# Attention: one ring of three PSUM banks in place of a ring of two and a bank for everything else

## What was changed

The bank of `misc` joins the ring, which then has three banks, and everything that was in either goes through it in order: maxima, values, q and k (`prep`), `fin`, `proj` and `rows`. `RingLayout` works out ahead of time which bank each use of a chunk gets: the bank used longest ago of those that are not held. `fin`, `proj` and `prep` hold their bank from the pair in which they are issued to the pair in which they are consumed. One semaphore counts what TensorE issued (`ring_mm`); each bank has its own for being free (`ring_free[i]`), in place of a common one and of `lo_done`, `ao_done` and `pj_done`. In the opening, the eight `prep` matmuls and the maxima go through the same ring. The number of maxima in each pair and the order of matmuls stay.

```diff
+BANKS = 3
+class RingLayout:
+    def __init__(self):
+        self.at, self.count, self.uses = {}, 0, [0] * BANKS
+        self.order, self.held = list(range(BANKS)), []
+    def put(self, what, hold=False, counted=True):
+        bank = [b for b in self.order if b not in self.held][0]
+        self.order.remove(bank)
+        self.order.append(bank)
+        self.uses[bank] += counted
+        self.at[what] = (self.count, bank, self.uses[bank])
+        self.count += 1
+        if hold:
+            self.held.append(bank)
+    def release(self, what):
+        if what in self.at:
+            self.held.remove(self.at[what][1])
+class RingCount:
+    def __init__(self):
+        self.mm, self.use = Tally(), [Tally(1) for _ in range(BANKS)]
+    def issued(self, lay, what):
+        return self.mm.value(lay.at[what][0] + 1)
+    def room(self, lay, what, counted=True):
+        return self.use[lay.at[what][1]].value(lay.at[what][2] - counted)
+    def freed(self, lay, what):
+        return self.use[lay.at[what][1]].value(lay.at[what][2])
...
-        S, A, O, M = pst("scores", [128, 4, CH]), pst("ring", [128, 2, CH]), pst("out_acc", [128, CH]), pst("misc", [128, CH])
+        S, A, O = pst("scores", [128, 4, CH]), pst("ring", [128, BANKS, CH]), pst("out_acc", [128, CH])
...
+        def layout(h, c, more, before):
+            lay = RingLayout()
+            for j, e in enumerate(ring(h, c, more)):
+                share = shares(e)
+                for what in share[0] + share[1]:
+                    lay.put(what)
+                if j == ROWS_AT and (c < LAST or prepped(h, more)):
+                    lay.put("rows", counted=False)
+                for what in share[2]:
+                    lay.put(what)
+                if before and j == FIN:
+                    lay.put("fin", hold=True)
+                if before and j == PROJ and before[0] == HEADS - 1:
+                    lay.put("proj", hold=True)
+                if j == PREP and prepped(h, more):
+                    lay.put("prep", hold=True)
+                for what in share[3]:
+                    lay.put(what)
+                for k, what in ((NUM, "fin"), (ADD, "proj"), (LO, "prep")):
+                    if j == k:
+                        lay.release(what)
+            return lay
...
-            def entry(what, nh, nc_):
+            def room(lay, what, counted=True):
+                pe.wait_ge(ring_free[lay.at[what][1]], rc.room(lay, what, counted))
+                return A[:, lay.at[what][1], :]
+            def entry(lay, what, nh, nc_):
                 kind, n = what
-                bank = A[:, rfr.n % 2, :]
-                pe.wait_ge(ring_free, rfr.next())
+                bank = room(lay, what)
...
-                        if j == PREP and prepped(h, more):
-                            if before:
-                                pe.wait_ge(ao_done, aod.value())
-                                if before[0] == HEADS - 1:
-                                    pe.wait_ge(pj_done, pjd.value())
-                            prep((h + 1) % HEADS, c)
+                        if j == PREP and prepped(h, more):
+                            prep(lay, "prep", (h + 1) % HEADS, c)
...
             for c in range(CPB):
-                if c > 0:
-                    pe.wait_ge(lo_done, lod.value())
-                prep(0, c)
+                prep(prologue, ("prep", c), 0, c)
```

More of the change, by code:

```diff
@@ L202, with advance, per @@
 ADDS = len(SUMMED) - 1
+BANKS = 3
[24 more added lines that the diff above has]
+        return self.use[lay.at[what][1]].value(lay.at[what][2])
+    def advance(self, lay):
+        self.mm.n += lay.count
+        for u, k in zip(self.use, lay.uses):
+            u.n += k
+    def per(self, lays):
+        return [(self.mm, sum(l.count for l in lays))] + [(u, sum(l.uses[b] for l in lays)) for b, u in enumerate(self.use)]
 def attention(nc, X, t):
@@ L221, in attention @@
         MC = sb("max_cols", [128, DT, 2], F16)
-        S, A, O, M = pst("scores", [128, 4, CH]), pst("ring", [128, 2, CH]), pst("out_acc", [128, CH]), pst("misc", [128, CH])
+        S, A, O = pst("scores", [128, 4, CH]), pst("ring", [128, BANKS, CH]), pst("out_acc", [128, CH])
         xb_ready, ready, primed, v_ready = sem("xb_ready"), sem("l0_ready"), sem("l0_primed"), sem("v_ready")
-        ring_mm, ring_free, prep_mm, hi_done, lo_done = sem("ring_mm"), sem("ring_free"), sem("prep_mm"), sem("hi_done"), sem("lo_done")
-        m_step, m_cols, m_rows, m_ready = sem("m_step"), sem("m_cols"), sem("m_rows"), sem("m_ready")
+        ring_mm, ring_free, hi_done = sem("ring_mm"), [sem(f"ring_free{i}") for i in range(BANKS)], sem("hi_done")
+        m_step, m_cols, m_ready = sem("m_step"), sem("m_cols"), sem("m_ready")
         b_mm, exp_done, pv_done, sum_done, o_copied = sem("b_mm"), sem("exp_done"), sem("pv_done"), sem("sum_done"), sem("o_copied")
-        fin_mm, ln_step, rs_done, ao_done = sem("fin_mm"), sem("ln_step"), sem("rs_done"), sem("ao_done")
-        pj_mm, pj_done = sem("pj_mm"), sem("pj_done")
+        ln_step, rs_done = sem("ln_step"), sem("rs_done")
         block = ctx.enter_context(nc.Block())
@@ L250, in ring @@
             return at
-        ringed = lambda h, c, more: sum(len(x) for x in ring(h, c, more))
         prepped = lambda h, more: h < HEADS - 1 or more
-        RING = sum(ringed(h, c, True) for h in range(HEADS) for c in range(CPB))
+        shares = lambda e: [e[0:1], e[1:2], e[2:3], e[3:]] if len(e) != 1 else [[], e, [], []]
+        def layout(h, c, more, before):
[20 more added lines that the diff above has]
+            return lay
+        lays = {(h, c, more): layout(h, c, more, (h - (c == 0), 0) if h + c > 0 else None) for h in range(HEADS) for c in range(CPB) for more in (True, False)}
+        tail, prologue = RingLayout(), RingLayout()
+        for what in ("fin", "proj"):
+            tail.put(what)
+        for what in [("v", g) for g in range(ET // 4)] + [("prep", c) for c in range(CPB)] + [("max", n) for n in range(ABLK)]:
+            prologue.put(what)
+        prologue.put("rows", counted=False)
+        lay_of = lambda h, c, more: lays[h, c if isinstance(c, int) else 1, more]
+        batch_lays = [lays[h, c, True] for h in range(HEADS) for c in range(CPB)] + [tail]
         CHUNKS = HEADS * CPB
@@ L302, in _ @@
         def _(dve):
-            for s, k in ((ring_free, 2), (exp_done, 2), (pv_done, 2 * SLOTS), (sum_done, ADDS), (o_copied, 1), (pj_done, 1), (primed, 1)):
+            for s, k in ((ring_free[0], 1), (ring_free[1], 1), (ring_free[2], 1), (exp_done, 2), (pv_done, 2 * SLOTS), (sum_done, ADDS), (o_copied, 1), (primed, 1)):
                 nc.vector.memset(M4[:, 0:1], 0.0).then_inc(s, k)
@@ L307, in _, with taken, entry @@
             dve.wait_ge(ready, 2)
-            rmm, rfr, ppm, hid = Tally(), Tally(2), Tally(), Tally()
-            ms, mr, rsd, pj, pv = Tally(), Tally(), Tally(), Tally(), Tally(2 * SLOTS)
-            def entry(what):
+            rc, hid = RingCount(), Tally()
+            ms, rsd, pv = Tally(), Tally(), Tally(2 * SLOTS)
+            def taken(lay, what):
+                dve.wait_ge(ring_mm, rc.issued(lay, what))
+                return A[:, lay.at[what][1], :], ring_free[lay.at[what][1]]
+            def entry(lay, what):
                 kind, n = what
-                bank = A[:, rmm.n % 2, :]
-                dve.wait_ge(ring_mm, rmm.next())
+                bank, free = taken(lay, what)
                 if kind == "max":
-                    nc.vector.reduce_max(M8[:, n % DT, n // DT:n // DT + 1], bank, AX.X).then_inc(ring_free, 1)
+                    nc.vector.reduce_max(M8[:, n % DT, n // DT:n // DT + 1], bank, AX.X).then_inc(free, 1)
                 else:
@@ L320, in entry, with split_low, row_max @@
                     nc.vector.tensor_copy(VS[:, 0:HEADS - 1, 4 * n:4 * n + 4, :].rearrange("p h t c -> p t h c"), quad[:, :, 0:HEADS - 1, :])
[L321 to L325, removed]
+                    nc.vector.tensor_copy(VN[:, 4 * n:4 * n + 4, :], quad[:, :, HEADS - 1, :]).then_inc(free, 1)
+            def split_low(lay, what, h, c):
+                bank, free = taken(lay, what)
                 dve.wait_ge(hi_done, hid.next())
                 qs, ks = QS[h % 2], KS[h % 2]
[L328 to L332, removed]
+                nc.vector.scalar_tensor_tensor(qs[64:96, cols(c)], bank[0:32], t.qk_b[0:32, h:h + 1], qs[0:32, cols(c)], ALU.add, ALU.subtract)
+                nc.vector.scalar_tensor_tensor(ks[32:64, cols(c)], bank[64:96], t.qk_b[64:96, h:h + 1], ks[64:96, cols(c)], ALU.add, ALU.subtract).then_inc(free, 1)
+            def row_max(lay, nh, nc_):
+                dve.wait_ge(ring_free[lay.at["max", ABLK - 1][1]], rc.freed(lay, ("max", ABLK - 1)))
                 nc.vector.reduce_max(M4[:], M8[:], AX.X).then_inc(m_step, 1)
@@ L337, in row_max, with finish @@
```

(155 more changed lines are left out.)

## What the kernel has to compute

```python
xn = group_norm(x, gn_w, gn_b)
qkv = einsum('oc,bchw->bohw', qkv_w, xn) + qkv_b       # reshaped to q, k, v: (B, 4, 32, 4096)
attn = einsum('bhcd,bhce->bhde', q, k) * C ** (-0.5)
attn = softmax(attn, axis=-1)
out = einsum('bhde,bhce->bhcd', attn, v)
out = einsum('oc,bchw->bohw', proj_w, out) + proj_b
return out + xn
```

## Baseline

| what | value |
| --- | --- |
| median of 3 runs | 7147.11 us (7140.6 to 7152.03) |
| profiled execution, its own time | 7151.72 us |
| profiled execution, its span | 7149.6 us |
| granted TensorE clock, mean of the span | 0.927 |
| attention (168 to 4400 us): TensorE / VectorE / ScalarE / GpSimd busy | 3839.53 / 3118.46 / 2635.99 / 3358.08 us of 4232 |
| granted clock in that stretch | 0.98 |
| before it (0 to 168 us): TensorE busy | 75.00 us |
| behind it (4400 to 7149 us): TensorE busy | 2045.15 us |

### Its profile

How to read it: one execution, slowest core, us unless ns; L and a number is a source line. 1 busy time by engine, 2 the same in 40 slices (tenths; PEclk the granted TensorE clock), 3 DMA queues, 4 the chain that set the end, 5 groups by cost and what they waited for, 6 DMA issues and landing times. The chain is left out here.

```text
span 7149.6 us, 91142 instructions
## 1 busy us (share of the span) xinstructions
PE 5959.7 (83%) x24908; PEld 1879.4 (26%) x24908; DVE 5474.4 (77%) x6692; ACT 4014.2 (56%) x4762; POOL 4837.9 (68%) x3306
## 2 busy tenths in 40 slices
PE   4999988999988999998899998578787787877756
PEld 1222222222222222222222222223232332333234
DVE  5777776777776777777777775599998999999965
ACT  2666655666655666656666665355555555555413
POOL 1888877878877887877778887065666656656622
PEclk7999999999999999999999999798888888888878
DMA  1000000000000000000000000033333333333301
GB/s 51 0 1 1 0 1 1 0 1 0 0 1 1 1 1 0 1 1 0 1 1 0 1 1 7 28 129 122 127 125 123 121 124 126 126 119 124 124 4 47
DMA packets 80468, 293.25 MB, mean 41 GB/s; under 512 B 6597, under 2 KB 8560, under 8 KB 79728
## 3 DMA queue, kind: packets, MB, share of 16 engines
q1 hardware_dynamic: 78844, 289.81, 11.6%
q10 hardware_dynamic: 1396, 0.70, 0.0%
HBM read 280.00 MB, written 10.49 MB: 41 GB/s over the span
## 5 line engine op out<-in xcount | busy, mean ns | idle before, releaser
L292 POOL TENSOR_TENSOR prob_sums<-prob_sums,probs 128x512 f32<-128x512 f32 x2560 | 3255.5, 1272 | 832.1 <-ACT probs L424 668.4
L317 DVE TENSOR_REDUCE block_max<-ring 128x1 f32<-128x512 f32 x4096 | 2621.3, 686 | 796.5 <-PE ring L456 788.0
L424 ACT ACTIVATE probs<-scores,qk_scale 128x1024 f32<-128x1024 f32 x2048 | 2215.6, 1112 | 1576.7 <-PE scores L478 1526.1
L456 PE MATMUL ring<-k_stack,q_stack 96*128 96x512 f16 x4096 | 1602.8, 392 | 348.5 <-DVE block_max L317 214.6
L1096 POOL TENSOR_TENSOR l_state_c<-l_state,l_bc_rows 128x1024 f32<-128x1024 f32 x512 | 1206.0, 2355 | 844.5 <-DVE l_state L1067 843.3
L492 PE MATMUL out_acc<-probs,v_tiles 128*32 128x512 f32 x8192 | 1491.5, 613 | 17.1 <-POOL prob_sums L292 17.0
L478 PE MATMUL scores<-q_stack,k_stack 98*128 (+1 forms) x4096 | 1415.4, 386 | 36.3 <-issue 9.6
L884 PE MATMUL l_y_acc<-l_state_c,l_ident 128*128 128x512 f32 x2048 | 1101.4, 675 | 293.4 <-POOL l_state_c L1096 293.3
L493 PE MATMUL out_acc<-probs,ones_sq 128*1 128x512 f32 x2560 | 1326.6, 600 | 0.0
L1067 DVE TENSOR_TENSOR_SCAN l_state<-l_decay,l_h_in 128x1024 f32<-128x1024 f32 x512 | 1169.4, 2284 | 20.2 <-ACT l_decay L981 7.8
L456 PEld LDWEIGHTS ring<-k_stack,q_stack 96*128 (+1 forms) x4096 | 395.5, 97 | 2119.2 <-DVE block_max L317 1762.0
(11 more groups left out here) (205 smaller groups left out, 4103.6 us busy)
## 6 DMA issues: line engine op xcount, KB each, us to landing
l_bc_rows<-l_bc_dram SPq DMA_DIRECT2D x256, 1024.0 KB, 5.1
x_all<-in_x SPq DMA_DIRECT2D x4, 2048.0 KB, 15.0
out<-out_tile SPq DMA_DIRECT2D x32, 256.0 KB, 2.0
l_bc_dram<-l_bc_rank SPq DMA_DIRECT2D x32, 64.0 KB, 1.6
conv_wt<-in_l_wt SPq DMA_DIRECT2D x1, 576.0 KB, 4.0
conv_wr<-in_l_wr SPq DMA_DIRECT2D x1, 576.0 KB, 4.9
qk_w<-in_qk_w ACTq DMA_DIRECT2D x1, 256.0 KB
l_w_in<-in_l_w_in SPq DMA_DIRECT2D x1, 256.0 KB
```

Of the source, the lines that this page charges most:

```text
L292: nc.gpsimd.tensor_tensor(PA[:, q, :], src(0) if i == 0 else PA[:, q, :], src(e), ALU.add).then_inc(sum_done, 1)
L317: nc.vector.reduce_max(M8[:, n % DT, n // DT:n // DT + 1], bank, AX.X).then_inc(ring_free, 1)
L424: nc.scalar.activation(P[:, j % NP, :, :], S[:, 2 * (j % 2):2 * (j % 2) + 2, :], ACT.Exp, scale=t.qk_scale[:, 1:2]).then_inc(exp_done, 1)
L456: m = nc.tensor.matmul(bank, QS[nh % 2][0:96, bass.ds(nc_ * CH + (n % DT) * 128, 128)], KS[nh % 2][0:96, (n // DT) * CH:(n // DT + 1) * CH ...
```

## Measured

Run time went up by 2.5%.

| | before | after |
| --- | --- | --- |
| median | 7145.12 us (7140.6 to 7152.03, 4 runs) | 7330.51 us (7304.99 to 7330.84, 4 runs) |
| ratio, 95% interval | | 1.025 (1.0226 to 1.0273): slower |
| profiled execution, own time / span | 7151.72 / 7149.6 us | 7304.99 / 7303.1 us |
| first row of maxima cast into q, start (end of the opening) | 140.7 us | 110.3 us |
| last one, start | 4407.9 us | 4563.3 us |

So the opening became 30.4 us shorter and the chunks 185.8 us longer; what lies behind the attention gave 2 us back: 153.5 us more in the span. The profiled execution after is the shortest of its four, with a granted clock of 0.915 over its span, while the other three took 7330 us at 0.910 or 0.911, so the median lies some 25 us above what the trace adds up to.

The account below looks back on a forecast made before the run. TensorE's order in the attention was taken as the bound: 0.5 us lost a chunk, 64 us, with 15 us behind the projection against 15 us back in the opening; 7147 + 64 = 7211, about 7210 us, 8 in 10 between 7090 and 7300.

Parts of the forecast that it names:

- The two new waits: TensorE in front of block 0 of pairs 7 and 12: 1.4 us (1.1 net) and 2.5 us, 3.6 us lost a chunk.
- the waits for a reduction: TensorE's waits in the attention for a bank to be reduced, 207.9 us; 2.85 us a chunk to be won.
- What was left: Per attention chunk, 3.6 us lost against 2.85 us won: 0.75 us, counted as 0.5, or 64 us.
- some slack: Slack in between in an attention chunk, for which the net loss was lowered from 0.75 to 0.5 us.
- the price of a wait: In TensorE's order in the attention, busy 91%, a wait mostly becomes time; 2.5 us at pair 12 counted as 2.5 us.
- Behind the projection's bank: Score blocks behind the bank the projection holds: perhaps 15 us added in 32 chunks.
- For the opening: In the opening the eight q/k projections no longer wait for each other: perhaps 15 us back.
- The other side: Attention: new waits fall where TensorE waits anyway, bank waits halve, 100 us won: 7047 us; faster given 0.26.

## Looking back

### Why the prediction was wrong

**Main cause.** The bank that is released is the oldest, so the very next score block goes into it and TensorE, which works in order, stands still until it is read: 2.38 us at pair 12 and 1.25 us at pair 7 of nearly every chunk (282.7 and 148.6 us, 119 times each). Around the end of the longer wait TensorE's granted clock fell from 2.4 to 1.2 GHz in 96 chunks, and the work behind it ran at 1.2 GHz for mostly 3.4 us. Of the 185.8 us by which the 127 chunks between the first and the last cast of maxima grew, about 112 come from this half clock, an estimate worked out below, and the rest from the waits themselves. With the released bank put last in the order, and nothing else changed, the kernel took 6904.4 us in place of 7330.51 us; before the change it took 7145.12 us.

**The two new waits, right in place and size.** The prediction put them in front of block 0 of pair 7 (1.4 us) and block 0 of pair 12 (2.5 us); measured were 1.25 and 2.38 us. It set them against the waits for a reduction that the third bank removes, and those went, from 207.9 to 0.2 us. But most of them were no waits for a bank alone: 101 of the 224, with 155.2 of the 207.9 us, ended 0.78 us after VectorE had made the low part of k, because the reduction stood behind it in VectorE's order, as in one chunk of the kernel before, where the low part of k ended at 2124.99 and TensorE went on at 2125.76 (VectorE's next work: start us, duration us):

```profile
2125.01 2.52 DVE L317 TENSOR_REDUCE block_max<-ring 128x1 f32<-128x512 f32 x4
```

At pair 12 the change thus moved a wait of 1.50 us at the third block to one of 2.38 us at the first, for the same work of VectorE.

What was left, by the prediction's count, was 0.75 us a chunk, lowered to 0.5 for "some slack", 64 us. Among chunks without a half-clock stretch, an ordinary one took 32.55 us before (32.5 and 32.6 in turn) and 33.1 us after, and 33.1 us too when eight repeated matmuls filled the longer wait: 0.55 us, about 70 us in 128 chunks. This is an estimate: in the last head of the first three batches it was some 1.5 us (33.4 to 33.7 before, 34.9 to 35.2 after), with the wait behind the projection in it. That 0.5 comes so near is partly luck, since no row was given for the slack.

**The step that failed: the price of a wait.** The prediction counted a wait of 2.5 us as 2.5 us. Half-clock stretches, in which TensorE's granted clock is 1.2 GHz, grew from 26 to 101 in number and from 162.7 to 421.7 us. What that costs was measured with the longer wait filled by eight repeated matmuls, which left the dependence as it was and took the kernel from 7330.51 to 7151.61 us: in the traces 358 us less of half clock made the chunks 155 us shorter, 0.43 us for each. The 259 us that the change added so come to 112 us; with the estimate of 70 us for plain waits that is 182 of the 185.8 us by which the chunks grew. The sum lacked this term altogether; without its 112 us the time would be some 7220 us in place of 7330, an estimate, near the forecast and inside its range.

The trace of the kernel before could have told: the last chunk of a head already waits up to 2.4 us at this place, 15 times, and it took 33.1 us in the two heads where the clock held there, and 34.7 to 36.1 us in the thirteen where it fell. The prediction used that wait to size the new one and left out the clock behind it.

The Trainium skill, "TensorE: Matmul & The Clock Gate", section "HAM oscillation — how this bites in real kernels", tells of the same pattern: a wait that recurs in every iteration lowers the clock each time, and the price is paid each time. This trace agrees for the most part, 96 stretches behind 119 such waits; the waits of that example are longer, 3 to 5 us for a transfer, than the 2.38 us here. The section "Terms" of the same page of the Trainium skill puts the price at half of the time spent at half clock. The 0.43 measured here is a little less; why is not shown, but in the stretch of one such chunk TensorE was busy for 3.17 of 3.40 us, and some stretches began before the wait had ended, so that not all of their time slowed work.

**The smaller terms.** Behind the projection's bank 15 us were counted; 18.2 us of waits were measured there. For the opening 15 us were to come back, and 30.4 us did: the eight q and k projections took from 70 to 116 us before the first block of maxima before the change, and from 70 to 89 us after it.

**The other side** was to come about if the new waits fell where TensorE waits anyway: 7047 us. They did not; TensorE's time at a stop was added nearly whole, as the kernel shows in which the bank of `fin` alone was put last at its release (7135.36 us): an ordinary chunk without a half-clock stretch gained 1.2 us for 1.25 us of wait. With the bank of q and k alone put last (7045.79 us) such a chunk gained 1.1 us for 1.45 us. The idea behind the change was worth more than that way out assumed: with the released bank put last an ordinary chunk took 30.9 us, 1.6 us less than before the change.

### What to carry to other kernels

Handing out the oldest bank suits users that hold a bank equally long; in this kernel the bank that had just been held for several pairs was the worst to hand out, and putting it last took two lines. When a change adds a recurring wait to TensorE, look in the trace of before for a place that already has such a wait, and read the granted clock and the matmul durations behind it: the wait may cost more than its length. Merging a private buffer into a shared ring ties its consumer's delay to whoever comes next in order, even though the number of buffers has grown.

### What the runs showed of the hardware

Not every wait lowered the clock. None of the waits of 1.25 us in front of pair 7 was followed by a half-clock stretch, also with that wait kept and the other shortened (13 stretches, all elsewhere). The waits of about 2.4 us at pair 12 were followed by one in 96 of 119 chunks. In the kernel before, 8 of its 26 stretches began some 1.6 us behind a wait of 1.6 to 1.7 us for a reduction, of which there were 44, so the length of one wait alone does not decide it; what else does is open. Eight repeated matmuls of about 0.22 us in the longer wait, whose results are written over, held the clock at 2.4 GHz there and saved 179 us of 7330.51 us.
